# Reordering the last attention units of a fused two-layer kernel, and moving row 0's preparation of the last stage into units 7 to 13

## The chip, the cores and the metric

The kernel runs on all 8 cores of one Trainium2 chip. Each core computes its own 2 of the 16 batch rows; the cores do not talk to each other. The metric is the device time of the slowest core, in microseconds, as the median of several runs. In the profile PE is TensorE, DVE is VectorE, ACT is ScalarE, POOL is GpSimd, SP is the engine that only issues DMAs.

## The reference

The reference is a chain of two adaptive-layernorm blocks over x of 16 x 256 x 128 (float32). Each block has two sublayers of the form x = x + gate * f(layernorm(x) * (1 + scale) + shift), where gate, scale and shift come from a small product of a condition vector. The four f are: a gated linear scan with an output product (SCAN); a feed-forward layer that picks one of 64 columns in each of 8 groups (CHOOSE); causal attention with 16 heads of 64 and rotary embedding (ATTEND); and a low-rank feed-forward layer with GELU (GELU). The change concerns the last two:

```
q, k, v = h @ wq.T, h @ wk.T, h @ wv.T          # 16 heads of 64, T = 256
scores = rope(q) @ rope(k).T * 64 ** -0.5       # causal
out = softmax(scores) @ v
x = x + ga * (out @ wo.T)
h = layernorm(x) * (1 + cb) + sb
x = x + gb * (gelu(h @ U1 @ V1 + b1) @ U2 @ V2 + b2)
```

## The kernel before

Each engine has its own instruction list, written out by hand; semaphores connect them, and each list is executed in its order. A core's 2 rows of 256 tokens are processed stage by stage (SCAN, CHOOSE, ATTEND, GELU), the two rows one behind the other.

**Attention in units.** The 16 heads of 2 rows make 16 units of two heads (UNITS = 16, PAIRS = 8): units 0 to 7 are row 0, units 8 to 15 row 1. A unit u passes through this pipeline:

- TensorE project(u) (L1038) makes q and k of the pair, 12 matmuls at L830 to L832, in the loop step u - 4 (AHEAD = 4).
- VectorE rotate_swap(u) (L472) and rotate_cos(u) (L478), also in the step u - 4; rotate_swap(u) first waits for the addition of unit u - 2.
- GpSimd times_sine(u) (L653, instruction L658), which waits for the swap, and add_turned(u) (L662, instruction L667), which writes qk. GpSimd's own loop is over the unit that it rotates, so its step u lies beside the step u - 4 of the other engines.
- TensorE scores(u) (L1052, matmuls L1064) in the loop step u - 2. It waits for the addition of unit u.
- VectorE row_max(2u) and row_max(2u + 1) (L489; L495, L497), ScalarE exps (L784; L789, L791), VectorE invert(u) (L500), which turns the sums into reciprocals.
- TensorE turn(u) (L1067; L1076, L1079) transposes the probabilities and the reciprocals into banks 4 and 5, ScalarE turned_to_sbuf (L776; L782) copies them out, TensorE weigh(u) (L1082; L1094) multiplies by v into bank 6, VectorE scale_heads(u) (L512; L521) multiplies by the reciprocals into oT, and TensorE project_out(u) (L1109; L1119) adds the pair's share of the output product into bank 7.

The main loop of TensorE (L1149) has in each step u: turn(u), project(u + 4), scores(u + 2), weigh(u), next_values(u), project_out(u - 1). VectorE's loop (L554): scale_heads(u - 1), the swap and cosine of unit u + 4, row_max(2u + 4), invert(u + 1), row_max(2u + 5). ScalarE's: exps(2u + 2), the two copies of unit u, exps(2u + 3). PSUM banks 2, 1, 3 hold scores in turn, bank 0 the projections.

**The last stage.** When row 0's eight units are done, apply_gate (VectorE, at step 9) and add_step (GpSimd, behind the addition of unit 14) make x of row 0. Its layernorm follows: find_stats and find_moments (VectorE, L308 and L313, in step 13), find_rstd (GpSimd, L598; L602), normalise (VectorE, L324, in step 15), to_d_major (TensorE, L860) and modulate (VectorE, L332). Row 1's attention ends in bank 7, is added to x (add_gated, L578) behind row 0's modulate, and goes the same way. GpSimd multiplies the output weights of the last stage by the gate, one 128x512 product for each row (gate_down, L691; L693), and the bias (L700); all of these wait for the fourth gate (gate_done), which VectorE's find_gate(GELU) (L369; L374) makes in step 13. Then come up (L1006), the GELU on ScalarE, down (L1022) and the final additions.

## Time and profile before

| | |
|---|---|
| time, median of 3 runs | 138.32 us (138.04 to 139.29) |
| profiled execution, its time | 137.55 us |
| span of its slowest core (core 1) | 135.8 us |
| spans of the other cores | 129.4 to 135.3 us |
| granted TensorE clock, core 1 and core 0 | 0.975 and 0.922 |
| PE busy | 120.3 us (89%) |
| DVE, POOL, ACT busy | 98.9, 72.8, 71.6 us |
| chain that ended last | PE 66%, DVE 20%, issue 4%, DMA 3%, ACT 2% |

The span runs from the first to the last instruction of the slowest core; the 1.7 us by which the time exceeds it lie around it. All rows of this document are of core 1, the slowest, unless another core is named. Times are microseconds from the start of the core's span. A busy share is an average over stages, so the stages are looked at one by one: attention runs from about 57 to 123 us, the last stage behind it.

### The profile page before, as it was taken

Reading aid. Unit: us, or ns where it says so; the run is one execution under the profiler, and the core shown is the slowest. Engines: PE = TensorE matmul, PEld = TensorE weight load, DVE = VectorE, ACT = ScalarE, POOL = GpSimd, SP = SyncE. Lnnn points to the kernel's source line nnn. Section 1 sums busy time; section 2 is a strip of 40 time slices with the busy share of each in tenths; the row PEclk is TensorE's granted clock in tenths of the full one; section 3 lists DMA queues with packets and bytes.
Section 4 is the critical chain, followed back from the end, with each engine's and each line's share of the span. In section 5 each row is a group of like instructions: output and inputs, shape, how many; then the busy total and the mean of one; then the engine's idle time right before and its main releaser. Section 6 shows DMA issues by size and latency. Waiting matters only on the chain.

```text
span 135.8 us, 2644 instructions; the slowest of 8 cores (129.4 to 135.8 us)
## 1 busy us (share of the span) xinstructions
PE 120.3 (89%) x832; PEld 90.9 (67%) x832; DVE 98.9 (73%) x360; ACT 71.6 (53%) x216; POOL 72.8 (54%) x75
## 2 busy tenths in 40 slices
PE   5979999947977999589999999999999999669892
PEld 2364488733856986367778887788877766558681
DVE  2476725998999497988877797777998876747531
ACT  4014026134451733566778666786667697651440
POOL 5239224694771047959785985556766830432500
PEclk9999999999995599999999999999999999999999
DMA  3780039980000000000000000000000000000011
GB/s 103 150 233 8 1 86 320 290 249 0 0 0 0 0 0 0 5 2 0 0 5 0 5 0 0 5 0 2 0 2 5 0 0 5 0 2 0 0 43 39
DMA packets 3386, 5.30 MB, mean 39 GB/s; under 512 B 789, under 2 KB 2332, under 8 KB 3372
## 3 DMA queue, kind: packets, MB, share of 16 engines
q1 hardware_dynamic: 3132, 5.06, 13.0%
q8 instruction: 7, 0.11, 0.4%
q0 software_dynamic: 96, 0.07, 0.3%
q14 instruction: 7, 0.06, 0.1%
q10 hardware_dynamic: 144, 0.00, 0.1%
HBM read 4.86 MB, written 0.26 MB: 38 GB/s over the span
## 4 chain that ended last, share of the span: by engine, by line
PE 66%; DVE 20%; issue 4%; DMA 3%; ACT 2%; POOL 1%; SPq 1%; POOLq 1%; DVEq 0%; ACTq 0%
PE bank L1094 9%; PE bank L1064 8%; PE bank L1076 7%; DVE xn L328 6%; PE bank L1119 6%; DMA x<-in_x_dram 3%; PE bank L830 3%; PE bank L831 3%; PE bank L832 3%; PE bank L863 3%; PE bank L851 3%; PE bank L1079 3%; PE bank L1034 2%; PE bank L1027 2%; PE bank L886 2%
## 5 line engine op out<-in xcount | busy, mean ns | idle before, releaser
L658 POOL TENSOR_TENSOR rope_b<-rope_s,rope_tab 128x512 f32<-128x512 f32 x16 | 20.5, 1279 | 20.6 <-DVE rope_s L476 20.6
L667 POOL TENSOR_TENSOR qk<-rope_a,rope_b 128x512 f32<-128x512 f32 x15 | 19.2, 1282 | 1.2
L782 ACT ACTIVATE turned<-bank 128x512 f32<-128x512 f32 x32 | 17.4, 596 | 4.2 <-PE bank L1079 4.0
L1094 PE MATMUL bank<-turned,val 128*64 128x256 f32 (+1 forms) x128 | 13.9, 338 | 2.9 <-ACT turned L782 1.8
L791 ACT ACTIVATE probs<-bank,nmax 128x256 f32<-128x256 f32 x32 | 15.4, 480 | 0.0
L602 POOL TENSOR_TENSOR rstd<-var_eps,minus_half 128x2 f32<-128x2 f32 x8 | 5.8, 723 | 17.3 <-DVE var_eps L321 17.3
L789 ACT ACTIVATE probs<-bank,nmax 128x128 f32<-128x128 f32 x32 | 11.8, 370 | 5.8 <-DVE nmax L497 5.8
L1094 PEld LDWEIGHTS bank<-turned,val 128*64 128x64 f32 x128 | 8.1, 136 | 10.2 <-issue 6.7
L497 DVE CUSTOM_DVE_ANT_0 bank<-bank,causal 128x256 f32<-128x256 f32 x32 | 14.9, 465 | 0.0
L1064 PE MATMUL bank<-qk 64*128 64x128 f32 (+1 forms) x128 | 14.8, 350 | 0.0
L1076 PE MATMUL bank<-ident,probs 128*128 128x128 f32 x96 | 13.2, 273 | 0.0
L773 ACT ACTIVATE val<-bank 128x256 f32<-128x256 f32 (+1 forms) x12 | 5.5, 456 | 12.8 <-PE bank L1036 12.7
L328 DVE TENSOR_SCALAR xn<-x,mean_var,rstd 128x128 f32<-128x128 f32 x16 | 11.1, 732 | 1.2 <-POOL rstd L602 1.2
L476 DVE STREAM_SHUFFLE rope_s<-bank 128x512 f32<-128x512 f32 x16 | 11.7, 730 | 0.0
L830 PE MATMUL bank<-h_hi,w_hi 128*128 128x256 f32 x32 | 10.7, 336 | 0.8 <-DVE rope_a L479 0.8
L1076 PEld LDWEIGHTS bank<-ident,probs 128*128 128x128 f32 x96 | 11.0, 141 | 0.3 <-issue 0.3
L495 DVE CUSTOM_DVE_ANT_0 bank<-bank,causal 128x128 f32<-128x128 f32 x32 | 9.5, 296 | 1.9 <-PE bank L1064 1.9
L479 DVE TENSOR_TENSOR rope_a<-bank,rope_tab 128x512 f32<-128x512 f32 x16 | 10.8, 675 | 0.0
L1064 PEld LDWEIGHTS bank<-qk 64*128 64x128 f32 x128 | 8.4, 186 | 2.4 <-issue 0.9
L831 PE MATMUL bank<-h_hi,w_lo 128*128 128x256 f32 x32 | 9.4, 294 | 0.0
L863 PE MATMUL bank<-ident,xn 128*128 128x128 f32 x16 | 4.2, 358 | 5.7 <-DVE xn L328 5.7
L832 PE MATMUL bank<-h_lo,w_hi 128*128 128x256 f32 x32 | 9.3, 290 | 0.0
(142 smaller groups left out, 294.3 us busy)
## 6 DMA issues: line engine op xcount, KB each, us to landing
w_attn<-in_w_attn_dram SPq DMA_DIRECT2D x3, 512.0 KB, 6.6
wmod<-in_wmod_dram SPq DMA_DIRECT2D x4, 192.0 KB, 4.6
w<-in_w_dram SPq DMA_DIRECT2D x2, 256.0 KB, 5.8
rope_tab<-in_rope_dram SPq DMA_DIRECT2D x1, 512.0 KB, 8.5
woT<-in_woT_dram SPq DMA_DIRECT2D x1, 512.0 KB, 9.9
x<-in_x_dram SPq DMA_DIRECT2D x2, 128.0 KB, 3.9
out_dram<-x SPq DMA_DIRECT2D x2, 128.0 KB, 1.7
m<-in_m_dram SPq DMA_DIRECT2D x1, 128.0 KB, 3.8
```

Of the source, the lines that this page charges most:

```text
L328: last = dve.tensor_scalar(xn[:, r, j, :], x[:, i, :], mean_var[:, n, i, 0:1], rstd[:, n, i:i + 1], ALU.subtract, ALU.mult)
L497: dve.tensor_tensor_reduce(s[:, P:3 * P], s[:, P:3 * P], causal[:, :], -1.0, FAR, ALU.add, ALU.min, nmax[:, h % 4, 1:2]).then_inc(nmax_don ...
L658: pool.tensor_tensor(rope_b[:, u % 2, :], rope_s[:, u % 2, :], rope_tab[:, 2:4, :].rearrange("p a t -> p (a t)"), ALU.mult)\
L667: pool.tensor_tensor(qk[:, u % QK_DEPTH, :], rope_a[:, u % 2, :], rope_b[:, u % 2, :], ALU.add)\
L782: act.activation(turned[:, h % 4, :], bank[TURN_BANKS[side]][:, :], ACT.Copy).then_inc(turned_out, 1)
L791: act.activation(probs[:, h % 4, P:3 * P], s[:, P:3 * P], ACT.Exp, bias=nmax[:, h % 4, 1:2], scale=-1.0, accum_out=rsum[:, h % 4, 1:2]).th ...
L830: pe.matmul(psum, w_hi_, m_hi, start=True, stop=False)
L831: pe.matmul(psum, w_lo_, m_hi, start=False, stop=False)
L832: return pe.matmul(psum, w_hi_, m_lo, start=False, stop=True)
L1064: last = pe.matmul(score_bank(h)[:, at], pair[:, queries], pair[:, keys], start=True, stop=True)
L1076: pe.transpose(bank[TURN_BANKS[side]][:, cols], probs[:, h % 4, cols], ident[:, :])
L1094: last = pe.matmul(bank[WEIGH_BANK][side, kt * P:T], val[:, t, kt, head * DH:(head + 1) * DH], turned[:, h % 4, 2 * kt * P:(2 + kt) * P], ...
```

## The change

It has four parts.

1. **Banks and order of unit 15.** turn(15) writes banks 0 and 3 instead of 4 and 5, weigh(15) bank 4 instead of 6. So turn(15) no longer waits for the copies of unit 14, nor weigh(15) for the scale of unit 14. TensorE's loop ends at unit 13, and behind it stand turn(14), project_out(13), turn(15), weigh(14), weigh(15), project_out(14), project_out(15). A new wait ahead of turn(15) is for row 0's h, which is read from bank 0. ScalarE does exps(31) ahead of the copies of unit 14. VectorE does row_max(31) ahead of invert(14).
2. **Row 0's layernorm earlier.** On VectorE find_stats and find_moments move from step 13 to 11, normalise from step 15 to 12, modulate from behind the loop to step 13. On TensorE to_d_major(GELU, 0) moves from behind unit 15 to the end of step 12, into bank 0. On GpSimd add_step moves from behind the addition of unit 14 to behind that of unit 13.
3. **The gate.** VectorE's find_gate(GELU) moves from step 13 to the end of step 7.
4. **The gated weights.** GpSimd's gate_down(0), with its waits for gate_done and the product, moves behind its step 9, gate_down(1) behind its step 11, the two bias products behind its step 13.

```diff
+LAST_TURN_BANKS = (0, 3)
+LAST_WEIGH_BANK = 4
...
+        def turn_bank(u, side):
+            return bank[(LAST_TURN_BANKS if u == UNITS - 1 else TURN_BANKS)[side]]
...
# VectorE
-            for u in range(UNITS):
+            for u in range(UNITS - 1):
...
                 if u + 2 < UNITS:
                     row_max(2 * u + 4)
-                if u + 1 < UNITS:
-                    invert(u + 1)
-                if u + 2 < UNITS:
+                if u == UNITS - 3:
                     row_max(2 * u + 5)
-                if u == UNITS - 3:
+                invert(u + 1)
+                if u < UNITS - 3:
+                    row_max(2 * u + 5)
+                if u == PAIRS - 1:
+                    find_gate(GELU)
+                if u == UNITS - 5:
                     dve.wait_ge(each["x"][0], nth("x", ATTEND))
                     find_stats(GELU, 0)
                     find_moments(GELU, 0)
-                    find_gate(GELU)
-                if u == UNITS - 1:
+                if u == UNITS - 4:
                     normalise(GELU, 0)
+                if u == UNITS - 3:
+                    modulate(GELU, 0, bank[0][:, 0:T], (h_hi, hT))
+            scale_heads(UNITS - 2)
             scale_heads(UNITS - 1)
-            modulate(GELU, 0, bank[4][:, 0:T], (h_hi, hT))
...
# GpSimd
-                if u == UNITS - 2:
+                if u == PAIRS + 1:
+                    pool.wait_ge(gate_done, GELU + 1)
+                    pool.wait_ge(uv2_copied, 1)
+                    gate_down(0)
+                if u == PAIRS + 3:
+                    gate_down(last_row)
+                if u == PAIRS + 5:
                     add_step(pool, ATTEND, 0)
+                    for r in range(ROWS):
+                        pool.tensor_tensor(b2_gated[:, r, :], b2[:, :], gate[0:1, GELU, r, :], ALU.mult)\
+                            .then_inc(b2_gate_in, 1)
             find_rstd(GELU, 0)
-            pool.wait_ge(gate_done, GELU + 1)
-            pool.wait_ge(uv2_copied, 1)
-            for r in range(ROWS):
-                pool.tensor_tensor(b2_gated[:, r, :], b2[:, :], gate[0:1, GELU, r, :], ALU.mult).then_inc(b2_gate_in, 1)
-            gate_down(0)
             find_low(pool, GELU, 0)
             find_rstd(GELU, last_row)
-            gate_down(last_row)
...
# ScalarE
+                if u == UNITS - 2:
+                    exps(2 * u + 3)
                 turned_to_sbuf(u, 0)
                 turned_to_sbuf(u, 1)
-                if u + 1 < UNITS:
+                if u < UNITS - 2:
                     exps(2 * u + 3)
...
# TensorE
-            for u in range(UNITS):
+            for u in range(UNITS - 2):
...
                 if u >= 1:
                     project_out(u - 1)
-            to_d_major(GELU, 0, halves(bank[4]))
+                if u == UNITS - 4:
+                    to_d_major(GELU, 0, halves(bank[0]))
+            turn(UNITS - 2)
+            project_out(UNITS - 3)
+            pe.wait_ge(each["h"][0], nth("h", GELU))
+            turn(UNITS - 1)
+            weigh(UNITS - 2)
+            weigh(UNITS - 1)
+            project_out(UNITS - 2)
             project_out(UNITS - 1)
```

The instruction lists at three places show the moves. First GpSimd, from the sine product of unit 8 on (rope_b is the sine product, qk the addition, w_attn<-uv2,gate is gate_down). Before, units 8, 9 and 10 follow each other:

```order
L658 TENSOR_TENSOR rope_b<-rope_s,rope_tab 128x512
L667 TENSOR_TENSOR qk<-rope_a,rope_b 128x512
L658 TENSOR_TENSOR rope_b<-rope_s,rope_tab 128x512
L667 TENSOR_TENSOR qk<-rope_a,rope_b 128x512
L658 TENSOR_TENSOR rope_b<-rope_s,rope_tab 128x512
L667 TENSOR_TENSOR qk<-rope_a,rope_b 128x512
```

Now, with units 8 to 11:

```order
L672 TENSOR_TENSOR rope_b<-rope_s,rope_tab 128x512
L681 TENSOR_TENSOR qk<-rope_a,rope_b 128x512
L672 TENSOR_TENSOR rope_b<-rope_s,rope_tab 128x512
L681 TENSOR_TENSOR qk<-rope_a,rope_b 128x512
L686 TENSOR_TENSOR w_attn<-uv2,gate 128x512
L672 TENSOR_TENSOR rope_b<-rope_s,rope_tab 128x512
L681 TENSOR_TENSOR qk<-rope_a,rope_b 128x512
L672 TENSOR_TENSOR rope_b<-rope_s,rope_tab 128x512
L681 TENSOR_TENSOR qk<-rope_a,rope_b 128x512
L686 TENSOR_TENSOR w_attn<-uv2,gate 128x512
```

gate_down(0) stands between the addition of unit 9 and the sine product of unit 10, gate_down(1) behind the addition of unit 11. The gate for which gate_down(0) waits is made on VectorE, between the row maxima of head 19 (bank 1) and scale_heads(7) (oT). Before:

```order
L495 ISA bank1,nmax<-bank1,causal 128x128
L495 ISA nmax 128x1
L497 ISA bank1,nmax<-bank1,causal 128x256
L497 ISA nmax 128x1
L521 TENSOR_TENSOR oT<-bank6,turned 128x256
L476 STREAM_SHUFFLE rope_s<-bank0 128x512
```

Now:

```order
L505 ISA bank1,nmax<-bank1,causal 128x128
L505 ISA nmax 128x1
L507 ISA bank1,nmax<-bank1,causal 128x256
L507 ISA nmax 128x1
L384 SCALAR_TENSOR_TENSOR gate<-gate_size,gate_sign 128x256
L531 TENSOR_TENSOR oT<-bank6,turned 128x256
L486 STREAM_SHUFFLE rope_s<-bank0 128x512
```

The gate is ahead of scale_heads(7) and of the swap of unit 12 (rope_s). The second place is TensorE at the end of loop step 12: weigh(12) in bank 6, project_out(11) in bank 7, then turn(13) in banks 4 and 5. Before:

```order
L1094 MATMUL bank6<-turned,val 64x256 x2
L1094 MATMUL bank6<-turned,val 64x128 x2
L1119 MATMUL bank7<-w_attn,oT 128x128 x2
L1076 MATMUL bank4<-ident,probs 128x128 x3
L1076 MATMUL bank5<-ident,probs 128x128 x3
L1079 MATMUL bank4<-ident,inv_wide 128x128
L1079 MATMUL bank5<-ident,inv_wide 128x128
L1064 MATMUL bank2<-qk 128x128
L1064 MATMUL bank1<-qk 128x128
L1064 MATMUL bank2<-qk 128x256
L1064 MATMUL bank1<-qk 128x256
```

Now:

```order
L1112 MATMUL bank6<-turned,val 64x256 x2
L1112 MATMUL bank6<-turned,val 64x128 x2
L1137 MATMUL bank7<-w_attn,oT 128x128 x2
L881 MATMUL bank0<-ident,xn 128x128 x2
L1094 MATMUL bank4<-ident,probs 128x128 x3
L1094 MATMUL bank5<-ident,probs 128x128 x3
L1097 MATMUL bank4<-ident,inv_wide 128x128
L1097 MATMUL bank5<-ident,inv_wide 128x128
L1082 MATMUL bank2<-qk 128x128
L1082 MATMUL bank1<-qk 128x128
L1082 MATMUL bank2<-qk 128x256
L1082 MATMUL bank1<-qk 128x256
```

The transpose of row 0's xn into bank 0 has come in ahead of turn(13). The third place is TensorE's end of attention, from weigh(14) to project_out(15). Before:

```order
L1094 MATMUL bank6<-turned,val 64x256 x2
L1094 MATMUL bank6<-turned,val 64x128 x2
L1119 MATMUL bank7<-w_attn,oT 128x128 x2
L1076 MATMUL bank4<-ident,probs 128x128 x3
L1076 MATMUL bank5<-ident,probs 128x128 x3
L1079 MATMUL bank4<-ident,inv_wide 128x128
L1079 MATMUL bank5<-ident,inv_wide 128x128
L1094 MATMUL bank6<-turned,val 64x256 x2
L1094 MATMUL bank6<-turned,val 64x128 x2
L1119 MATMUL bank7<-w_attn,oT 128x128 x2
L863 MATMUL bank4<-ident,xn 128x128 x2
L1119 MATMUL bank7<-w_attn,oT 128x128 x2
```

Now, from turn(15):

```order
L1094 MATMUL bank0<-ident,probs 128x128 x3
L1094 MATMUL bank3<-ident,probs 128x128 x3
L1097 MATMUL bank0<-ident,inv_wide 128x128
L1097 MATMUL bank3<-ident,inv_wide 128x128
L1112 MATMUL bank6<-turned,val 64x256 x2
L1112 MATMUL bank6<-turned,val 64x128 x2
L1112 MATMUL bank4<-turned,val 64x256 x2
L1112 MATMUL bank4<-turned,val 64x128 x2
L1137 MATMUL bank7<-w_attn,oT 128x128 x4
L1037 MATMUL bank6<-b2_gated,ones 128x256
L1029 MATMUL bank0<-h_hi,uv1_hi 128x256
L1029 MATMUL bank0<-h_hi,uv1_lo 128x256
```

turn(15) is now in banks 0 and 3 and ahead of weigh(14), weigh(15) in bank 4 follows weigh(14) at once, and the transpose that stood between the last two project_outs is gone.

## Rows read from the trace of the kernel before

**Rows 1.** Windows of core 1: window and its length, busy PE PEld DVE ACT POOL, PEclk, DMA.

```profile
92.00:109.00 17.00, 17.00 (x153) 13.73 (x148) 14.76 (x69) 12.03 (x44) 11.97 (x11) 1.00 0.01 2
109.00:118.00 9.00, 7.24 (x64) 5.42 (x64) 6.54 (x35) 7.13 (x27) 1.71 (x3) 1.00 0.01 2
...
```

**Rows 2.** Timeline of GpSimd: start us, us, engine line op, idle before and its releaser.

```profile
75.91 1.28 POOL L667 TENSOR_TENSOR qk<-rope_a,rope_b 128x512 f32<-128x512 f32 x1
77.14 1.28 POOL L684 TENSOR_TENSOR w_attn<-woT,gate 128x512 f32<-128x512 f32 x1
...
84.33 1.28 POOL L667 TENSOR_TENSOR qk<-rope_a,rope_b 128x512 f32<-128x512 f32 x1
87.21 1.28 POOL L658 TENSOR_TENSOR rope_b<-rope_s,rope_tab 128x512 f32<-128x512 f32 x1 [1.60 <-DVE rope_s L476]
88.56 1.28 POOL L667 TENSOR_TENSOR qk<-rope_a,rope_b 128x512 f32<-128x512 f32 x1
...
105.98 0.74 POOL L296 TENSOR_TENSOR x<-x,step 128x256 f32<-128x256 f32 x1
...
117.98 0.86 POOL L700 TENSOR_TENSOR b_gated<-b,gate 1x128 f32<-1x128 f32 x2
...
```

**Rows 3.** Timeline of all engines around scores(10), 93.3 to 96 us.

```profile
93.57 0.42 DVE L521 TENSOR_TENSOR oT<-bank,turned 128x256 f32<-128x256 f32 x1
...
94.72 0.93 PE L1064 MATMUL bank<-qk 64*128 64x128 f32 x8
...
94.84 0.73 DVE L476 STREAM_SHUFFLE rope_s<-bank 128x512 f32<-128x512 f32 x1
...
95.64 1.27 POOL L658 TENSOR_TENSOR rope_b<-rope_s,rope_tab 128x512 f32<-128x512 f32 x1 [1.58 <-DVE rope_s L476]
...
```

**Rows 4.** Windows of core 0, 42 to 46 us.

```profile
42.00:46.00 4.00, 3.84 (x21) 3.32 (x21) 2.59 (x6) 1.66 (x3) 0.00 (x0) 0.57 0.00 0
...
```

**Rows 5.** Windows of core 1, 41 to 47 us.

```profile
41.00:47.00 6.00, 5.33 (x26) 4.74 (x27) 3.86 (x10) 2.82 (x4) 0.28 (x1) 0.50 0.00 0
...
```

**Rows 6.** Windows of core 0 behind its last matmul.

```profile
134.60:135.20 0.60, 0.00 (x0) 0.00 (x0) 0.00 (x0) 0.00 (x0) 0.00 (x0) 0.54 0.00 0
...
```

**Rows 7.** Timeline of VectorE, 20.3 to 21 us.

```profile
20.57 0.60 DVE L328 TENSOR_SCALAR xn<-x,mean_var,rstd 128x128 f32<-128x128 f32 x2
```

**Rows 8.** Windows of core 1 over the same stretch.

```profile
20.50:21.20 0.70, 0.70 (x5) 0.70 (x5) 0.70 (x4) 0.00 (x0) 0.00 (x0) 1.00 1.17 345
...
```

**Rows 9.** Timeline of all engines, 112 to 129 us.

```profile
112.11 0.82 PE L1076 MATMUL bank<-ident,probs 128*128 128x128 f32 x6
...
112.60 0.42 DVE L521 TENSOR_TENSOR oT<-bank,turned 128x256 f32<-128x256 f32 x1
...
116.15 0.48 DVE L310 BATCH_NORM_STATS2 stats<-x 128x6 f32<-128x128 f32 x2
...
117.03 0.42 DVE L374 SCALAR_TENSOR_TENSOR gate<-gate_size,gate_sign 128x256 f32<-128x256 f32 x1
...
117.85 0.87 PE L1094 MATMUL bank<-turned,val 128*64 128x256 f32 x8 [1.16 <-DVE oT L521]
...
121.39 0.87 PE L1094 MATMUL bank<-turned,val 128*64 128x256 f32 x8 [1.16 <-ACT turned L782]
...
122.96 0.61 PE L1119 MATMUL bank<-w_attn,oT 128*128 128x128 f32 x4
...
124.14 0.41 DVE L584 TENSOR_TENSOR x<-x,bank 128x256 f32<-128x256 f32 x1
...
126.30 1.26 POOL L693 TENSOR_TENSOR w_attn<-uv,gate 128x512 f32<-128x512 f32 x1
126.37 1.53 DVE L328 TENSOR_SCALAR xn<-x,mean_var,rstd 128x128 f32<-128x128 f32 x2 [0.80 <-POOL rstd L602]
...
126.40 1.16 PE L1027 MATMUL bank<-w_attn,hid 128*128 128x128 f32 x8
...
127.95 0.44 PE L863 MATMUL bank<-ident,xn 128*128 128x128 f32 x2 [0.39 <-DVE xn L328]
...
```

More of the change, by code:

```diff
@@ L243, in score_bank, with weigh_bank @@
             return bank[SCORE_BANKS[h % 3]]
+        def turn_bank(u, side):
+            return bank[(LAST_TURN_BANKS if u == UNITS - 1 else TURN_BANKS)[side]]
+        def weigh_bank(u):
+            return bank[LAST_WEIGH_BANK if u == UNITS - 1 else WEIGH_BANK]
         def project_bank(u):
@@ L521, in scale_heads @@
                 dve.tensor_tensor(oT[:, u % 2, :].rearrange("p (j t) -> p j t", j=NT),
-                                  bank[WEIGH_BANK][:, 0:T].rearrange("p (j t) -> p j t", j=NT),
+                                  weigh_bank(u)[:, 0:T].rearrange("p (j t) -> p j t", j=NT),
                                   turned[:, heads, 3 * P:4 * P], ALU.mult).then_inc(oT_out, 1)
@@ L668, in add_turned, with gate_down @@
                     .then_inc(added_by_pool, 1)
+            def gate_down(r):
+                pool.tensor_tensor(uv2_gated[:, r, :, :], uv2[:, :, :],
+                                   gate[:, GELU, r, :].unsqueeze(1).to_broadcast([P, FC, D]), ALU.mult)\
+                    .then_inc(uv2_gate_in, 1)
             pool.wait_ge(s_attn_c, 32)
@@ L686, in _ @@
                                        ALU.mult).then_inc(woT_gate_in, 1)
-                if u == UNITS - 2:
+                if u == PAIRS + 1:
[5 more added lines that the diff above has]
+                if u == PAIRS + 5:
                     add_step(pool, ATTEND, 0)
+                    for r in range(ROWS):
+                        pool.tensor_tensor(b2_gated[:, r, :], b2[:, :], gate[0:1, GELU, r, :], ALU.mult)\
+                            .then_inc(b2_gate_in, 1)
             find_rstd(GELU, 0)
-            def gate_down(r):
-                pool.tensor_tensor(uv2_gated[:, r, :, :], uv2[:, :, :],
-                                   gate[:, GELU, r, :].unsqueeze(1).to_broadcast([P, FC, D]), ALU.mult)\
-                    .then_inc(uv2_gate_in, 1)
-            pool.wait_ge(gate_done, GELU + 1)
-            pool.wait_ge(uv2_copied, 1)
-            for r in range(ROWS):
-                pool.tensor_tensor(b2_gated[:, r, :], b2[:, :], gate[0:1, GELU, r, :], ALU.mult).then_inc(b2_gate_in, 1)
-            gate_down(0)
             find_low(pool, GELU, 0)
             find_rstd(GELU, last_row)
-            gate_down(last_row)
         @block.scalar
@@ L781, in turned_to_sbuf @@
                     act.wait_ge(oT_out, u - 1)
-                act.activation(turned[:, h % 4, :], bank[TURN_BANKS[side]][:, :], ACT.Copy).then_inc(turned_out, 1)
+                act.activation(turned[:, h % 4, :], turn_bank(u, side)[:, :], ACT.Copy).then_inc(turned_out, 1)
             def exps(h):
@@ L1067, in turn @@
             def turn(u):
-                if u >= 1:
+                if 1 <= u < UNITS - 1:
                     pe.wait_ge(turned_out, 2 * u)
@@ L1075, in turn @@
                         cols = slice(blk * P, (blk + 1) * P)
-                        pe.transpose(bank[TURN_BANKS[side]][:, cols], probs[:, h % 4, cols], ident[:, :])
+                        pe.transpose(turn_bank(u, side)[:, cols], probs[:, h % 4, cols], ident[:, :])
                 pe.wait_ge(inv_done, u + 1)
                 for j in range(NT):
-                    pe.transpose(bank[TURN_BANKS[j]][:, 3 * P:4 * P], inv_wide[:, u % 2, j, :], ident[:, :])\
+                    pe.transpose(turn_bank(u, j)[:, 3 * P:4 * P], inv_wide[:, u % 2, j, :], ident[:, :])\
                       .then_inc(turned_ps, 1)
@@ L1085, in weigh @@
                     pe.wait_ge(L[ATTEND]["v"][t], PAIRS if t else 4)
-                if u >= 1:
+                if 1 <= u < UNITS - 1:
                     pe.wait_ge(oT_out, u)
@@ L1093, in weigh @@
                         side, head = slice((h % 2) * DH, (h % 2 + 1) * DH), h % H
-                        last = pe.matmul(bank[WEIGH_BANK][side, kt * P:T], val[:, t, kt, head * DH:(head + 1) * DH],
+                        last = pe.matmul(weigh_bank(u)[side, kt * P:T], val[:, t, kt, head * DH:(head + 1) * DH],
                                          turned[:, h % 4, 2 * kt * P:(2 + kt) * P], start=(kt == 0), stop=(kt == 1),
```

## The prediction

> **What bounds the kernel now.** I read the windows by stage first, then the chain of waits from 88 us to the end, then the timeline of each engine around the moved steps. From 92 to 109 us TensorE is busy 17.00 of 17.00 us at full clock [rows 1]: units 8 to 11 are bound by TensorE and the other engines have slack. From 109 to 118 us it is busy 7.24 of 9, so 1.76 us are open: here each unit waits for a scale on VectorE or a copy on ScalarE, for instance 1.16 us ahead of weigh(14) and 1.16 us ahead of weigh(15) [rows 1, 9]. After the last project_out the chain runs through row 1's addition, its statistics, normalise and the last stage. So a delay in units 8 to 11 is paid in full if it is longer than GpSimd's lead, and a gain in the tail is real only on the chain.
>
> **A new wait on GpSimd, in unit 8 (the largest term).** GpSimd works four units ahead. Its last addition of unit 9 is the row at 84.33 us, that of unit 10 the row at 88.56 us [rows 2]. The change puts gate_down(0) behind the addition of unit 9, and it begins with a wait for the fourth gate. VectorE makes that gate (find_gate(GELU)) now at the end of its loop step u = 7, between the row maxima of head 19 and scale_heads(7). In the trace of before scale_heads(7) starts at 93.57 us [rows 3]; it is the last scale ahead of the swap of unit 12. So GpSimd, free at 84.33 + 1.28 = 85.61 us, stands until 93.57 + 0.42 (the gate's duration [rows 9]) + 0.07 (from the end of a VectorE step to the start on GpSimd; VectorE's swap at 94.84 to 95.57, GpSimd's next step 95.64 [rows 3]) = 94.06 us. Queued behind it are the sine product and the addition of unit 10, which before ran at 87.21 and 88.56 us [rows 2]. The 0.42 stays uncontended since GpSimd is idle while it waits.
>
> What follows on GpSimd, each by its row: gate_down(0) has the form of the 128x512 products that are there; from the addition at 75.91 to the product behind it at 77.14 is 1.23 us, from a sine product to its addition 88.56 - 87.21 = 1.35 us, and the addition itself is 1.28 us [rows 2]. So the addition of unit 10 ends at 94.06 + 1.23 + 1.35 + 1.28 = 97.92 us, where before it ended at 89.84. scores(10) on TensorE waits for it, and TensorE's queue is in order: it started at 94.72 us [rows 3], so the lead was 4.88 us, the delay is 8.08 us, and 3.2 us of it are paid; with the hop 97.98 - 94.72 = 3.26 us. Everything in TensorE's queue behind scores(10) (weigh(8), project_out(7), turn(9)) stands too, as does VectorE's swap of unit 12, which waits for the same addition and was at 94.84 us. TensorE is the bound there, so nothing gives it back. I take **+3.3 us**. The bounds: 2.8 if GpSimd's steps run closer together than in these rows, 3.8 if the gate waits for VectorE's read of the maxima and a slower hop.
>
> Afterwards GpSimd has work queued: by the same pitches the additions of units 11, 12, 13 and 14 end about 100.5, 104.3, 106.9 and 111.1 us, with gate_down(1), the addition to x (0.74) and the two bias products (0.86 together [rows 2]) between them, and their scores, moved by 3.3, come at about 101.9, 105.8, 109.7 and 112.8 us. No second wait of this kind.
>
> **The clock behind the gap.** TensorE then stands 3.2 us in a place where it never stood. At the end of the kernel core 0 shows a granted clock of 0.54 from 134.6 us on, 2 us after its last matmul [rows 6]; of the eight cores six fell within 2.7 us of their last matmul, two had not fallen when the trace ended. Once down, core 0 worked at the lower level inside 42 to 46 us (a mean of 0.57 over 4 us [rows 4], so some 3.4 us at 0.50, which is 1.2 GHz; 1.00 is 2.4), and core 1 the whole of 41 to 47 us [rows 5]. If the clock falls 2.0 to 2.7 us into the gap and stays down 3.4 us, 2.2 to 2.8 us of TensorE's work behind the gap run at half speed and lose half: 1.1 to 1.4 us, and as this stage is TensorE's, they are paid. I take **+1.3 us**; the bounds are 0 (no fall) and 3 (a stretch as long as core 1's). The Trainium skill (TensorE: Matmul & The Clock Gate, section "HAM oscillation — how this bites in real kernels") says that when matmuls come in bursts with long waits between them, the array is back at half rate when the next burst begins. By that rule the sum is the one with the 1.3 us; if the clock held through the gap, it would be the first rival's.
>
> **The tail, where the change gains.** Times here are those of before, without the 3.3 us.
> - Unit 11: statistics of row 0 (two bn_stats, two aggregates, one addition) come ahead of scale_heads(11). They take 117.03 - 116.15 = 0.88 us [rows 9]; VectorE waits for scores(14) right behind that scale, and weigh(12) had 0.3 us of waiting for ScalarE's copies, so little is left: I cost it at nothing, 0.3 at most.
> - Unit 12: normalise runs before scale_heads(12), so from 112.60 us [rows 9]. Beside an idle GpSimd the pair takes 0.60 us [rows 7, 8]: xn at 113.20. TensorE has to_d_major(GELU, 0) ahead of turn(13), which started at 112.11 [rows 9]: it now waits and transposes (two transposes, 0.2) until about 113.5. **A new wait, +1.4 us.**
> - Units 13 to 15: turn(15) has banks 0 and 3 and stands ahead of weigh(14), exps(31) ahead of the copies, weigh(15) has bank 4. The two waits of 1.16 us [rows 9] become a wait of project_out(13) for scale_heads(13), which stands behind the maxima of head 31 and modulate, and one of weigh(15) for the copies of unit 15. Each lies between 0 and 1.16; I take 0.5 each, so 2.3 - 1.0 = **-1.3 us**. weigh(15) starts about where it did, 121.4 us. Behind it the transpose between the last two project_outs is gone: -0.1 on the last one, which ended at 122.96 + 0.61 = 123.57 [rows 9].
> - Row 1's addition started at 124.14, behind modulate of row 0 [rows 9]; now modulate is long done, and it starts at about 123.5: **-0.6 us**. up(0) too is no longer behind h and starts 0.6 earlier.
> - Row 1's normalise took 1.53 us beside gate_down(1), which ran from 126.30 to 127.56 [rows 9]; with that product in unit 11 the pair takes 0.60 [rows 7]: **-0.9 us**.
> - That makes -1.5, but TensorE does the first half of down(0) ahead of row 1's transpose: 1.0 us from 126.40 [rows 9], from 125.8 now, to 126.8, and the transpose was at 127.95. So the gain at it is **1.2 us**, and what follows is unchanged. Bounds of the tail: 0 (if the two waits shrink less) and 1.7.
>
> **Sum.** Profiled execution: span 135.8, time 137.55 us; 137.55 + 3.3 + 1.3 - 1.2 = 140.95. That execution is 0.77 us under the median of the three runs, 138.32; the same difference on it gives 138.32 + 3.4 = **141.7 us**, +2.5%.
>
> **The rivals.**
> - The clock holds through the gap: 138.32 + 3.3 - 1.2 = 140.4 us. For it: the two cores whose clock had not fallen 2.7 us after their last matmul. Against: the six others, and that the time is that of the slowest core.
> - The tail gives nothing: the new wait of 1.4 us at to_d_major(GELU, 0) is kept because ScalarE and VectorE hold units 14 and 15 as before: 138.32 + 3.3 + 1.3 = 142.9 us. For it: the last units are a chain across three engines. Against: the 0.9 us of normalise and the 0.6 us of modulate lie behind them.
> - The lower clock stays twice as long: 138.32 + 3.3 + 3.0 - 1.2 = 143.4 us.
> - The other side, faster: the gate is there before GpSimd's lead is used up, so gate_down costs only its own 1.23 us twice in GpSimd's idle time, and the tail alone is left: 138.32 - 1.2 = 137.1 us, down to 136.6. It decides by the gate's end: later than 94.72 - 1.28 - 1.35 - 1.23 - 0.14 (two hops), about 90.7 us, and TensorE waits. By [rows 2, 3] it ends at 94.0, and VectorE's list has the whole of its steps 5 to 7 between the swap of unit 9 and the gate; so this would need my unit numbers to be off by one.
>
> **How the numbers follow.** The forecast 0.46; clock holds 0.25; tail nothing 0.12; long stretch 0.11; no stall 0.06. The range 139.8 to 143.6 takes in the clock-holds case with its bound of the stall, and the two slow ones; it leaves out the sixth of the chance that lies below and above. A measurement of this kernel tells about 1% (1.4 us) from no change. Only the last rival lies within 1% or below, and a small stall with no fall of the clock touches it: faster 0.02, within 1% 0.07, slower 0.91.
>
> **What would show it.** After: GpSimd idle for some 8.4 us ahead of gate_down(0), released by VectorE's gate; TensorE idle 3.2 us ahead of scores(10), released by GpSimd's addition; a granted clock of 0.50 for some 2 to 3 us of the following work; TensorE waiting about 1.2 us for xn ahead of turn(13); row 1's normalise at 0.60 us, with row 1's addition right behind project_out(15). Wrong if scores(10) starts without a wait, or if the distance from weigh(15) to the end is not shorter than the 14.4 us of before by some 1.2.

## The result and the profile after

The changed kernel takes **143.13 us** (median of 4 runs, 142.09 to 143.31); the kernel before took 138.62 us beside it on the same chip (4 runs, 138.04 to 139.29). The ratio is **1.034**, 95% interval 1.026 to 1.043: slower by 3.5 to 5.9 us. The forecast was 141.7 with a range of 139.8 to 143.6. In this document a median is of all executions, a ratio of the undisturbed ones alone (those of the faster of the chip's two states), so it can differ a little from the quotient of two medians.

All rows after are of core 7, the slowest, unless another core is named. Spans and mean granted clock of that core and of core 3, which comes up below:

```profile
core 3: 133.3 us, clock 0.949
...
core 7: 141.4 us, clock 0.952
```

**The loss.** First the timeline of GpSimd (start us, us, engine line op, idle before and its releaser):

```profile
86.17 1.28 POOL L681 TENSOR_TENSOR qk<-rope_a,rope_b 128x512 f32<-128x512 f32 x1
95.89 1.29 POOL L686 TENSOR_TENSOR w_attn<-uv,gate 128x512 f32<-128x512 f32 x1 [8.44 <-DVE gate L384]
97.13 1.27 POOL L672 TENSOR_TENSOR rope_b<-rope_s,rope_tab 128x512 f32<-128x512 f32 x1
98.48 1.26 POOL L681 TENSOR_TENSOR qk<-rope_a,rope_b 128x512 f32<-128x512 f32 x1
```

gate_down(0) stands 8.44 us for VectorE's gate. Behind it in the queue are the sine product and the addition of unit 10; both run without a wait of their own and end at 99.74. What that does to TensorE, in its timeline:

```profile
92.33 0.93 PE L1082 MATMUL bank<-qk 64*128 64x128 f32 x8
99.79 1.65 PE L1082 MATMUL bank<-qk 64*128 64x128 f32 x8 [3.17 <-POOL qk L681]
```

scores(9) starts at 92.33. The pitch of a unit in this stage is 4.22 us (before, scores(10) at 94.72 [rows 3] followed scores(9) by that much), so scores(10) was due at 96.55 and comes 3.24 late. The wait is 3.17 us on all eight cores.

The windows behind the gap (window, its length, busy PE PEld DVE ACT POOL, granted clock, DMA):

```profile
96.00:98.00 2.00, 0.62 (x6) 0.42 (x4) 0.15 (x1) 1.75 (x6) 2.00 (x2) 1.00 0.00 0
98.00:100.00 2.00, 0.21 (x2) 0.21 (x4) 0.00 (x0) 0.00 (x0) 1.92 (x3) 0.89 0.00 0
100.00:102.00 2.00, 2.00 (x12) 1.16 (x14) 1.79 (x6) 0.00 (x0) 1.92 (x2) 0.50 0.01 4
102.00:104.00 2.00, 2.00 (x18) 1.48 (x15) 1.90 (x11) 0.91 (x4) 2.00 (x3) 0.76 0.00 0
104.00:106.00 2.00, 2.00 (x21) 1.54 (x19) 0.90 (x4) 1.60 (x5) 1.92 (x2) 1.00 0.05 12
```

The clock is at 1.00 (2.4 GHz) when TensorE runs dry, at 0.50 (1.2 GHz) when it starts again, and back at 1.00 from about 103 on. From scores(10) to weigh(12) it takes 117.30 - 99.79 = 17.51 us; before it was 16.04, from 94.72 [rows 3] to weigh(12):

```profile
110.76 0.87 PE L1094 MATMUL bank<-turned,val 128*64 128x256 f32 x8 [0.30 <-ACT turned L782]
```

So this stretch is 1.47 us longer, and TensorE is busy all through it but for some 0.3 us ahead of weigh(12), before and now. Not all of it is the clock's: gap_filled, below, leaves about 1.3 for the clock and 0.2 for steps of VectorE that the wait has made late. On core 3 the clock stayed low far longer:

```profile
90.00:92.00 2.00, 1.84 (x10) 1.19 (x12) 1.42 (x4) 0.00 (x0) 1.92 (x3) 0.50 0.02 4
92.00:94.00 2.00, 2.00 (x11) 1.29 (x10) 1.96 (x12) 0.92 (x4) 2.00 (x3) 0.50 0.00 0
94.00:96.00 2.00, 2.00 (x12) 2.00 (x11) 0.45 (x2) 0.03 (x1) 1.92 (x2) 0.50 0.04 8
```

There the same stretch takes 109.22 - 90.16 = 19.06 us, 3.0 more than before; that core is not the slowest. On the other seven it takes 17.49 to 17.63.

**The tail.** Timeline of TensorE, the lines that answer to [rows 9]:

```profile
117.30 0.87 PE L1112 MATMUL bank<-turned,val 128*64 128x256 f32 x8 [0.33 <-DVE oT L531]
...
119.77 0.44 PE L881 MATMUL bank<-ident,xn 128*128 128x128 f32 x2 [0.95 <-DVE xn L338]
...
122.24 0.87 PE L1112 MATMUL bank<-turned,val 128*64 128x256 f32 x8 [0.30 <-ACT turned L798]
...
125.13 0.71 PE L1137 MATMUL bank<-w_attn,oT 128*128 128x128 f32 x4 [0.51 <-DVE oT L531]
...
127.78 0.87 PE L1112 MATMUL bank<-turned,val 128*64 128x256 f32 x8 [0.26 <-ACT turned L798]
128.58 1.31 PE L1137 MATMUL bank<-w_attn,oT 128*128 128x128 f32 x8
129.82 0.69 PE L1037 MATMUL bank<-b_gated,ones 1*128 1x256 f32 x2
130.44 0.39 PE L1029 MATMUL bank<-h_hi,uv_hi 128*128 128x256 f32 x1
...
132.69 1.16 PE L1045 MATMUL bank<-w_attn,hid 128*128 128x128 f32 x8
133.68 0.38 PE L881 MATMUL bank<-ident,xn 128*128 128x128 f32 x2
```

And VectorE's for row 1:

```profile
129.93 0.42 DVE L598 TENSOR_TENSOR x<-x,bank 128x256 f32<-128x256 f32 x1 [0.80 <-PE bank L1137]
...
132.15 0.60 DVE L338 TENSOR_SCALAR xn<-x,mean_var,rstd 128x128 f32<-128x128 f32 x2 [0.80 <-POOL rstd L616]
```

The two waits of 1.16 [rows 9] are now 0.51 and 0.26; a new one of 0.95 stands ahead of the transposes of row 0's xn; row 1's normalise takes 0.60 where it took 1.53 [rows 9]. The cores of one execution start attention at different times (scores(0) lies between 46.8 and 53.2 us in the profile before, between 45.4 and 55.0 in the changed one), but the distances behind weigh(12) repeat within 0.04 us from core to core, so from here on they are read instead of times (in us; down(1) is TensorE's last group of matmuls):

| | weigh(12) to weigh(15) | weigh(15) to up(0) | up(0) to row 1's transposes | weigh(12) to down(1) |
|---|---|---|---|---|
| before | 10.63 | 2.73 | 3.83 | 20.34 |
| changed | 10.48 | 2.66 | 3.24 | 19.45 |
| product_late | 10.48 | 2.66 | 3.31 | 19.59 |
| old_end_order | 12.02 | 2.65 | 3.23 | 20.98 |
| product_one_later | 10.26 | 2.66 | 3.24 | 19.22 |
| turn_xn_later | 9.09 | 2.66 | 3.24 | 18.05 |
| bias_in_gap | 9.38 | 1.86 | 3.23 | 17.53 |

(Core 7 for the changed kernel, core 1 for the others. gate_early's are those of the changed kernel.) The tail thus gives 0.89 us. From weigh(15) to the end of the core's span it is now 141.4 - 127.78 = 13.6 us where it was 14.4: 0.8 shorter, and not the 1.2 that the prediction had set as its test.

Where the time went, on the two profiled executions (137.55 us before, 143.31 changed, a difference of 5.76): 3.24 for the stall, 1.47 for the stretch behind it (the clock and the late steps), -0.89 for the tail, 3.8 in all. Another 1.83 lies ahead of the change: core 7's scores(9) started at 92.33, core 1's before at 90.50, and their first scores stood as far apart (54.99 against 53.15). The program ahead of that point is the same in both kernels, and in the thirteen profiles of this case, whatever the kernel, the last core's first scores lie anywhere between 48.7 and 55.0; so I take this part for the scatter with which attention starts, not for the change. Some 0.1 us lies outside of these stretches. The 3.8 lies inside the measured 3.5 to 5.9.

### The profile page after: what moved, and what is told of

It reads as the page before. It is cut to its first block, busy times and chain, and to the rows that moved or that the text cites. A ratio compares the mean times of both kernels' runs of the same rounds, so it can differ in the third digit from the quotient of the medians.

```text
span 141.4 us, 2643 instructions; the slowest of 8 cores (133.3 to 141.4 us)
## 1 busy us (share of the span) xinstructions
PE 123.6 (87%) x832; PEld 92.9 (66%) x832; DVE 97.3 (69%) x360; ACT 71.8 (51%) x216; POOL 72.5 (51%) x75
## 4 chain that ended last, share of the span: by engine, by line
PE 63%; DVE 15%; issue 10%; POOL 4%; DMA 4%; ACT 2%; SPq 1%; POOLq 0%; ACTq 0%; DVEq 0%
PE bank L1112 7%; PE bank L1082 7%; DVE xn L338 5%; PE bank L1094 5%; PE bank L1137 5%; PE bank L983 4%; DMA x<-in_x_dram 4%; PE bank L1045 3%; PE bank L869 3%; PE bank L848 3%; PE bank L850 2%; PE bank L849 2%; PE bank L881 2%; PE bank L1097 2%; POOL qk L681 2%
## 5 line engine op out<-in xcount | busy, mean ns | idle before, releaser
L1082 PE MATMUL bank<-qk 64*128 64x128 f32 (+1 forms) x128 | 15.5, 363 | 3.2 <-POOL qk L681 3.2
L1112 PE MATMUL bank<-turned,val 128*64 128x256 f32 (+1 forms) x128 | 14.6, 351 | 0.9 <-ACT turned L798 0.6
L338 DVE TENSOR_SCALAR xn<-x,mean_var,rstd 128x128 f32<-128x128 f32 x16 | 9.7, 649 | 1.2 <-POOL rstd L616 1.2
```

The source lines that it names most:

```text
L338: last = dve.tensor_scalar(xn[:, r, j, :], x[:, i, :], mean_var[:, n, i, 0:1], rstd[:, n, i:i + 1], ALU.subtract, ALU.mult)
L1082: last = pe.matmul(score_bank(h)[:, at], pair[:, queries], pair[:, keys], start=True, stop=True)
L1112: last = pe.matmul(weigh_bank(u)[side, kt * P:T], val[:, t, kt, head * DH:(head + 1) * DH], turned[:, h % 4, 2 * kt * P:(2 + kt) * P], sta ...
```

## The experiments

My theory: two edits make the whole loss, the gate at VectorE's step 7 and the product that waits for it on GpSimd; the price is what the wait leaves of GpSimd's lead of 4.88 us, and the clock adds to it. The main rivals: the loss grows with GpSimd's idle time whether or not the lead covers it; the fall of the clock costs nothing; the tail gave nothing. Where no ratio is given below, there is no interval for it, and the argument goes by the trace.

**wait_alone.** The kernel before with those two edits only:

```diff
+                if u == PAIRS - 1:
+                    find_gate(GELU)
                 if u == UNITS - 3:
...
-                    find_gate(GELU)
...
+                if u == PAIRS + 1:
+                    pool.wait_ge(gate_done, GELU + 1)
+                    pool.wait_ge(uv2_copied, 1)
+                    gate_down(0)
...
-            gate_down(0)
             find_low(pool, GELU, 0)
```

> The kernel before with two edits only: the gate at the end of VectorE's step 7, and gate_down(0) with its waits behind GpSimd's step 9. The end of attention and row 0's layernorm are as before. Theory: the whole loss and none of the gain: TensorE waits 3.2 us at scores(10), the lower clock costs 1.5 us of the work behind it: 138.6 + 4.7 = 143.3 us, ratio 1.034. VectorE has the gate's 0.3 us less in step 13, where it is on the chain: 143.0 to 143.3. Rival (part of the loss lies in the reordered end): 141 to 142.

Measured: 142.93 us (5 runs), ratio 1.030, 1.026 to 1.035, before 138.98. Timelines of GpSimd and TensorE on its core 7:

```profile
87.31 1.28 POOL L673 TENSOR_TENSOR w_attn<-uv,gate 128x512 f32<-128x512 f32 x1 [8.45 <-DVE gate L374]
...
91.20 1.37 PE L1066 MATMUL bank<-qk 64*128 64x128 f32 x8 [3.17 <-POOL qk L668]
```

The same 8.45 and 3.17, and 17.60 us from scores(10) to weigh(12). The two edits alone make the loss. All distances of the tail are those of before. By the rows this kernel should be 0.9 us slower than the changed one, as it has the loss without the gain; the medians, 142.93 and 143.13, don't show that, so they scatter by about as much. The profiled execution took only 138.78 us (the five went up to 143.9): none of its cores began attention later than 48.7 us. Its slowest core is core 5, where the same stretch takes 19.03 us, as on core 3 of the changed kernel.

**gate_early.** The changed kernel with the gate back where nothing waits for it, ahead of VectorE's attention steps:

```diff
             find_gate(ATTEND)
+            find_gate(GELU)
...
-                if u == PAIRS - 1:
-                    find_gate(GELU)
```

> The changed kernel with one line moved: VectorE makes the fourth gate right behind the third, ahead of the attention loop, instead of at the end of loop step 7. Theory (the loss is the wait of gate_down(0) for that gate, and the clock that falls in the gap): no idle time of GpSimd ahead of gate_down(0) beyond its usual wait, scores(10) without a wait, full clock from unit 8 to 13, and what is left is the tail's gain: 138.6 - 0.9 = 137.7 us, ratio 0.993. Rival A (the two 1.3 us products in GpSimd's list themselves are too much for it): scores(10) or scores(12) still wait, time 139 to 141. Rival B (the loss is in the reordered end): about 142 to 143, as changed.

Measured: 138.04 us (12 runs), ratio 0.992, 0.983 to 1.000, before 138.98. Measured a second time, as **gate_early_again**:

> The same kernel as gate_early, run once more beside the three that differ from it in one place each. Theory (the whole loss is the wait for the fourth gate and the clock behind it): ratio to the kernel before 0.985 to 1.000 again; no wait of scores(10) for GpSimd; from the start of weigh(12) to row 0's last addition 21.4 to 21.7 us, as in the changed kernel (21.51), against 22.40 before. Rival (the tail gave nothing, the small gain is scatter): the ratio's interval lies round 1.00 and the stretch is 22.2 or more.

Measured: 137.63 us (10 runs), ratio 0.992, 0.988 to 0.997, before 138.71. Timeline of GpSimd on core 1 of the second run, and TensorE's scores(10):

```profile
84.66 1.28 POOL L680 TENSOR_TENSOR qk<-rope_a,rope_b 128x512 f32<-128x512 f32 x1
85.90 1.28 POOL L685 TENSOR_TENSOR w_attn<-uv,gate 128x512 f32<-128x512 f32 x1
87.52 1.27 POOL L671 TENSOR_TENSOR rope_b<-rope_s,rope_tab 128x512 f32<-128x512 f32 x1 [0.35 <-DVE rope_s L486]
88.87 1.27 POOL L680 TENSOR_TENSOR qk<-rope_a,rope_b 128x512 f32<-128x512 f32 x1
...
95.04 0.93 PE L1081 MATMUL bank<-qk 64*128 64x128 f32 x8
```

The product lies in what was idle time of GpSimd, the addition of unit 10 ends at 90.14 and scores(10) runs 4.9 us later with no wait. So it is not the product itself that costs, but its wait for the gate. From scores(10) to weigh(12) it takes 16.07 us. What is left of the change is its tail: the gain of 0.8% (0.3 to 1.2% by the second interval) fits the 0.89 us of the table.

**gate_step6.** The changed kernel with the gate one step earlier, at the end of VectorE's step 6:

```diff
-                if u == PAIRS - 1:
+                if u == PAIRS - 2:
                     find_gate(GELU)
```

> The changed kernel with the gate at the end of loop step 6 instead of 7, so 4.2 us earlier. By the lead worked out in the prediction (no wait if the gate ends before about 90.7 us on the clock of the kernel before; in step 6 it ends at about 89.8) GpSimd still stands about 4.2 us ahead of gate_down(0), but the addition of unit 10 ends about 1.0 us before scores(10) needs it: no wait on TensorE, 137.7 us, as with the early gate. Rival (the cost grows with GpSimd's idle time, not from a threshold): half of the loss stays, about 140.5 us.

Measured: 138.01 us (4 runs, 133.02 to 138.79), before 138.98. The profiled execution is the one of 133.02, in which no core began attention later than 49.4 us. On core 2, its slowest, the wait is

```profile
86.12 1.28 POOL L686 TENSOR_TENSOR w_attn<-uv,gate 128x512 f32<-128x512 f32 x1 [4.23 <-DVE gate L384]
```

4.23 us long, and it costs nothing: the addition of unit 10 ends at 89.99, scores(10) starts at 91.00 without a wait. So it is a threshold, as the theory has it, and not a cost in proportion to GpSimd's idle time.

**product_one_later.** The threshold from its other side: the gate stays at step 7, and the product goes behind the rotation of unit 10:

```diff
-                if u == PAIRS + 1:
+                if u == PAIRS + 2:
                     pool.wait_ge(gate_done, GELU + 1)
```

> The changed kernel with the fourth gate left behind VectorE's step 7, but GpSimd's product for row 0 (with its wait for that gate) one unit later, behind the rotation of unit 10 in place of unit 9. Theory (what decides is which rotation stands behind the waiting product, and its lead): GpSimd reaches the product 4.2 us later and waits 4.2 us in place of 8.4; the addition of unit 11 then ends 1.0 us before scores(11) is due (in core 1 of the changed kernel: gate at 89.9, product 1.27, sine 1.26 and addition 1.28 with 0.1 between, so 93.8, and scores(11) due at 94.8). No wait of TensorE for qk, no fall of the clock there, ratio to the kernel before 0.985 to 1.000, 4 to 5 us less than the changed kernel. Rival (what costs is the wait of GpSimd itself, or VectorE's gate inside step 7): half of the loss stays, a ratio near 1.017.

Measured: 138.15 us (12 runs), ratio 0.995, 0.985 to 1.006, before 138.20. GpSimd, then scores(11), on core 1:

```profile
94.38 1.29 POOL L686 TENSOR_TENSOR w_attn<-uv,gate 128x512 f32<-128x512 f32 x1 [4.23 <-DVE gate L384]
95.62 1.28 POOL L672 TENSOR_TENSOR rope_b<-rope_s,rope_tab 128x512 f32<-128x512 f32 x1
96.98 1.28 POOL L681 TENSOR_TENSOR qk<-rope_a,rope_b 128x512 f32<-128x512 f32 x1
...
98.92 0.93 PE L1082 MATMUL bank<-qk 64*128 64x128 f32 x8
```

The addition ends 98.26, 0.66 us ahead of scores(11) (I had expected 1.0). No wait, and a granted clock of 1.00 in every window from 85 to 105. So the wait for the same gate costs 4.7 us where it stands ahead of the rotation of unit 10, and no wait of TensorE for qk where it stands ahead of that of unit 11. It did cost 0.4 us elsewhere, which I hadn't foreseen (0.65 more from scores(10) to weigh(12), 0.23 less behind it): see the last section.

**gap_filled.** The changed kernel with 13 matmuls whose result nobody reads, ahead of scores(10) and behind a wait for their bank to be free:

```diff
+                if u == PAIRS:
+                    pe.wait_ge(exp_done, 2 * (u + 2) - 1)
+                    keep_warm(SCORE_BANKS[2 * (u + 2) % 3], 13)
                 if u + 2 < UNITS:
                     scores(u + 2)
```

> The changed kernel, with 13 matmuls of 512 columns on a filler tile, in a free score bank, put into TensorE's list ahead of scores(10): about 2.9 us of work that nothing uses, inside the gap of 3.2 us. Theory (the gap costs 3.2 us by itself and the lower clock behind it 1.5 us): the clock stays at 1.00, the gap is still there in time, and the time is 143.1 - 1.5 = 141.6 us, 1.0 to 1.5 us under the changed kernel. Rival (the lower clock costs nothing since other engines set the pace behind the gap): 143.1 us with the clock at 1.00.

Measured: 141.85 us (6 runs, 139.54 to 153.68), before 138.98. The stall remains, filled up to 0.36 us, and the clock does not fall. Timeline of TensorE, then the windows, core 1:

```profile
97.40 0.93 PE L1082 MATMUL bank<-qk 64*128 64x128 f32 x8 [0.36 <-POOL qk L681]
```

```profile
96.00:98.00 2.00, 1.64 (x13) 0.82 (x11) 0.16 (x2) 0.00 (x0) 1.92 (x3) 1.00 0.00 0
98.00:100.00 2.00, 2.00 (x20) 1.43 (x17) 1.96 (x9) 0.16 (x1) 1.92 (x3) 1.00 0.01 4
```

From scores(10) to weigh(12) it takes 16.24 us on every core (within 0.01), where it was 17.49 to 17.63 on seven cores of the changed kernel and 16.07 in gate_early: the clock's share is 1.3 to 1.4 us, 0.17 is paid for the wait even at full clock, and it is the idle time that lowers the clock.

**product_late.** gate_early with the second product where it stood before:

```diff
-                if u == PAIRS + 3:
-                    gate_down(last_row)
...
             find_rstd(GELU, last_row)
+            gate_down(last_row)
```

> gate_early with GpSimd's second product of W_down and gate back behind row 1's rstd, as it stood before. Theory: VectorE's normalise of row 1 is shut out by the product again and takes 1.5 us in place of 0.60; the transposes of row 1's xn then wait 0.1 to 0.3 us for it where they waited for nothing, since TensorE was 0.6 us behind it, so 0.1 to 0.4 us more than gate_early. Rival (the 0.6 against 1.53 us was the chance of one execution, or has to do with other traffic): the normalise still takes 0.60 and nothing moves.

Measured: 137.61 us (12 runs), beside gate_early's 137.63. On core 1:

```profile
120.59 1.26 POOL L685 TENSOR_TENSOR w_attn<-uv,gate 128x512 f32<-128x512 f32 x1
120.66 1.54 DVE L338 TENSOR_SCALAR xn<-x,mean_var,rstd 128x128 f32<-128x128 f32 x2 [0.80 <-POOL rstd L615]
```

The normalise is long again, 1.54 against 0.60, whenever the product runs beside it; so that is no chance of one execution. But of the 0.94 us only 0.14 reach down(1) (19.59 against 19.45), and row 1's transposes come 0.07 later: the low end of what was expected.

**old_end_order.** gate_early with the old order of the last units, and the old banks:

```diff
-            for u in range(UNITS - 2):
+            for u in range(UNITS):
                 turn(u)
...
-            turn(UNITS - 2)
-            project_out(UNITS - 3)
-            pe.wait_ge(each["h"][0], nth("h", GELU))
-            turn(UNITS - 1)
-            weigh(UNITS - 2)
-            weigh(UNITS - 1)
-            project_out(UNITS - 2)
```

> gate_early with the order of the last units and their banks as before (turn(15) behind weigh(14) in banks 4 and 5, weigh(15) in bank 6, exps and row maxima in their old order); row 0's input still comes from the early xn. Theory: the two waits of 1.16 us ahead of weigh(14) and weigh(15) are back in place of 0.51 and 0.26, so weigh(12) to weigh(15) takes 1.2 to 1.4 us more than gate_early's 10.48, that is 11.7 to 11.9; up(0) then comes as much later: a ratio near 1.001, 1.2 to 1.4 us over gate_early. Rival (the reorder gave nothing and all of the tail's gain is the early xn): weigh(12) to weigh(15) stays at 10.5.

Measured: 139.28 us (6 runs), before 138.20. Timeline of TensorE, core 1, weigh(14) and weigh(15):

```profile
120.53 0.87 PE L1107 MATMUL bank<-turned,val 128*64 128x256 f32 x8 [1.16 <-ACT turned L795]
124.08 0.87 PE L1107 MATMUL bank<-turned,val 128*64 128x256 f32 x8 [1.16 <-ACT turned L795]
```

Both waits are back and the stretch is 12.02 - 10.48 = 1.54 us longer, a little more than the 1.2 to 1.4 expected. Beside the 10.63 of before it also isolates the early input of row 0: 12.02 - 10.63 = 1.39 us of loss, which the reorder's 1.54 just repays. The time is 0.8% above before, where a ratio near 1.001 was expected; of these 1.1 us the rows show 0.64 (20.98 against 20.34).

**turn_xn_later.** gate_early with the transposes of row 0's xn one step later:

```diff
                 if u + 2 < UNITS:
                     scores(u + 2)
+                if u == UNITS - 3:
+                    to_d_major(GELU, 0, halves(bank[0]))
...
-                if u == UNITS - 4:
-                    to_d_major(GELU, 0, halves(bank[0]))
```

> gate_early with the transposes of row 0's modulated input issued one step later, between scores(15) and weigh(13). Theory: TensorE reached them 0.95 us too early in step 12, and in step 13 it stood idle 0.30 us ahead of weigh(13) anyway, so the wait of 0.95 goes and weigh(12) to weigh(15) shrinks from 10.48 to between 9.5 and 10.0: 0.5 to 0.95 us less than gate_early, a ratio near 0.987. Rival (VectorE's chain of oT and of the maxima sets the pace of the last steps): the waits ahead of weigh(13) and project_out(13) grow by what the wait for xn loses, and the time stays at gate_early's.

Measured: 137.11 us (6 runs, 134.69 to 147.64), beside gate_early's 137.63; the times don't settle it, the trace does. weigh(12) to weigh(15) takes 9.09, 1.4 us less than gate_early's on all eight cores, more than expected. Core 7:

```profile
113.75 0.93 PE L1081 MATMUL bank<-qk 64*128 64x128 f32 x8
114.61 0.44 PE L880 MATMUL bank<-ident,xn 128*128 128x128 f32 x2
114.98 0.87 PE L1111 MATMUL bank<-turned,val 128*64 128x256 f32 x8
```

weigh(13) follows at once, 3.54 us behind weigh(12), the pace of the other units: the transposes lie wholly in a time in which TensorE waited for ScalarE's copies. So not only the wait of 0.95 goes but the work itself is hidden.

**bias_in_gap.** turn_xn_later with row 0's bias ahead of weigh(15) (its bank exchanged with row 1's):

```diff
-DOWN_Y = (6, 5)
+DOWN_Y = (5, 6)
...
             weigh(UNITS - 2)
+            down_bias(0)
             weigh(UNITS - 1)
...
-            down_bias(0)
             up(0)
```

> turn_xn_later with row 0's down_bias moved from ahead of up(0) to between weigh(14) and weigh(15). Theory: it takes 0.69 us ahead of up(0) in the changed kernel, and 0.26 of this fits into the wait ahead of weigh(15) for ScalarE; the addition of row 0 then comes as much later as is not hidden, but up(0) itself waits for nothing: weigh(15) to up(0) shrinks from 2.66 to about 2.0, weigh(14) to weigh(15) grows by 0.4; 0.2 to 0.3 us less in all. Rival (up(0) waits for GpSimd's addition or ScalarE instead): up(0) shows a new wait of 0.3 or more and nothing is gained.

Measured: 136.42 us (6 runs), ratio 0.984, 0.977 to 0.991, before 138.71. weigh(15) comes 0.29 later, up(0) follows it 0.80 sooner, down(1) starts 0.5 sooner than in turn_xn_later, more than expected. up(0) shows no wait. Core 1, weigh(15) and up(0):

```profile
113.96 0.87 PE L1111 MATMUL bank<-turned,val 128*64 128x256 f32 x8
115.82 0.36 PE L1028 MATMUL bank<-h_hi,uv_hi 128*128 128x256 f32 x1
```

Measured a second time, as **bias_in_gap_again**:

> The same kernel as bias_in_gap once more, for a second interval beside old_end_order: ratio to the kernel before 0.98 to 0.988, last matmul group starts 17.54 us behind weigh(12) where it is 20.34 before, so 2.8 us less than before in the tail and nothing elsewhere. Rival (its gain was the chip's scatter): a ratio of 0.99 or more.

Measured: 135.91 us (7 runs), ratio 0.987, 0.979 to 0.995, before 138.20. This version beats both kernels, by some 1.5% against before and by 5% or so against the changed one. Its tail is 2.8 us shorter than before; of these the medians show 2.3 both times.

## Why the prediction was right, and which step of the tail failed

**The wait on GpSimd, +3.3: right.** 8.44 us of idle time (8.4 forecast), 3.17 us of TensorE idle (3.2), scores(10) 3.24 late. wait_alone shows that these two edits make it, gate_step6 and product_one_later that the lead decides. No second wait of this kind came, as forecast.

**The clock, +1.3: right on the slowest core.** It fell within the gap, 0.2 us ahead of scores(10), and TensorE worked at the lower level until about 103, for 3.2 us where 2.2 to 2.8 were forecast. gap_filled shows the cause and prices it at 1.3 to 1.4; the other 0.2 of the 1.47 I had not foreseen. The Trainium skill (TensorE: Matmul & The Clock Gate, section "HAM oscillation — how this bites in real kernels") tells that after a long wait the array starts its next burst at half rate; the trace agrees on five of the eight cores, with 0.50 behind a gap of 3.17 us, while on cores 0, 1 and 6 the clock fell only 0.2 to 0.6 us after scores(10) had begun, at about the same price (17.6 us to weigh(12)). The rival of a long stretch came true on core 3, with 3.0 us, the value of its bound. That it had no effect is luck: that core was the first to start attention, and on core 7 it would have carried this execution past the range (143.31 + 19.06 - 17.51 = 144.9).

**The tail, -1.2: right in sign, too large; it was -0.89.** By its steps:
- Unit 11, 0 to 0.3 for the statistics: right, 0.03. weigh(12) waits 0.33 for the scale where it waited 0.30 for the copies.
- Unit 12, +1.4: right, 1.39 by old_end_order (0.95 of wait, the rest the transposes).
- The reorder, -1.3: it gave -1.54; I had put each of the two waits that stay at 0.5, and they were 0.51 and 0.26.
- Row 1's addition 0.6 earlier behind weigh(15): right, 2.15 us instead of 2.75.
- Row 1's normalise 1.53 to 0.60: right in size, but worth only 0.14 at down(1), as product_late shows. The prediction had seen the limit, the first half of down(0).
- **"up(0) too is no longer behind h and starts 0.6 earlier": this step failed.** From weigh(15) it starts 0.07 earlier, 2.66 against 2.73, and that is the transpose which is gone. up(0) needs h, but it did not stand for h in the kernel before either. The bias (L1019, down_bias) and up(0) of row 0 there, with VectorE's h:

```profile
123.23 0.54 DVE L337 TENSOR_SCALAR h_hi<-bank,modT 128x256 fp32r<-128x256 f32 x1 [0.51 <-PE bank L863]
123.50 0.69 PE L1019 MATMUL bank<-b_gated,ones 1*128 1x256 f32 x2
124.12 0.38 PE L1011 MATMUL bank<-h_hi,uv_hi 128*128 128x256 f32 x1
```

h_hi, which the first matmuls of up(0) read, was there at 123.77, and TensorE, which worked off project_out(15) and row 0's down_bias without a pause, came to up(0) only at 124.12. Both still stand ahead of it. bias_in_gap shows that it is this queue that sets up(0): with down_bias out of the way it follows weigh(15) after 1.86 us. So the limit that I had named, the first half of down(0), moved by 0.22 from weigh(12) (0.15 from the units, 0.07 here) and not by 0.6, and the gain behind it ended at 0.89 in place of 1.2. By its own test, 1.2 us from weigh(15) to the end, the prediction of the tail was wrong: that distance shrank by 0.8.

**The sum** was +3.4, the parts measured +3.8: 0.2 more behind the stall, the tail's gain 0.3 less, the stall 0.1 less. The median differs by 4.5, with an interval of 3.5 to 5.9; what of this is more than 3.8 no experiment tells from the scatter with which attention starts. By the time alone, 143.13, two rivals lie closer than the forecast of 141.7: no gain in the tail (142.9) and the long stretch (143.4). It is the rows that decide against them, with 0.89 us gained in the tail and 3.4 us of low clock on the slowest core.

## What to carry to other kernels

Ahead of every wait that is put into an in-order queue, write down the end of the awaited step, the steps queued behind the wait, and when each of them is due; while the lead covered it a wait of 4.2 us cost nothing here, and of the wait of 8.4 us the 3.2 us past the lead were paid in full, with the clock on top. If a step can't be made earlier, move the waiting one behind the next item that is due: one unit here was worth 4.3 us by the rows from scores(10) to down(1). And an engine that seems to wait for an input may merely be working off its own queue in that time; the wait is worth only what stays idle once that work is counted.

## What the runs showed of the hardware

- An idle gap of 3.17 us dropped the granted clock to 0.50 on all eight cores, in the changed kernel and in wait_alone, between 0.5 us ahead of scores(10) and 0.6 us behind its start; the same gap filled up to 0.36 us left it at 1.00 on all eight. How long it stayed low differed between cores with the same gap: by the window means 3.4 us on seven cores of the changed kernel and 6.8 us on core 3, and in wait_alone 3.4 us on seven and 6.8 us on core 5. Each time the core with the long stretch was the one whose clock had fallen first, 0.41 and 0.47 us ahead of scores(10). No run shows why.
- GpSimd's work holds up small VectorE steps too. In product_one_later the additions came later and one lay beside VectorE's var_eps (core 1):

```profile
110.09 1.26 POOL L681 TENSOR_TENSOR qk<-rope_a,rope_b 128x512 f32<-128x512 f32 x1
110.54 0.84 DVE L331 TENSOR_SCALAR var_eps<-mean_var 128x2 f32<-128x2 f32 x1
111.29 0.41 DVE L531 TENSOR_TENSOR oT<-bank,turned 128x256 f32<-128x256 f32 x1
```

A step that takes 0.17 us on 128x2 elements took 0.84 and ended within 0.03 us of GpSimd's addition; the scale behind it came later by as much, and weigh(12) waited 0.98 us in place of 0.33. That the addition is the cause is read from the coinciding ends; no run moves it away alone. The Trainium skill (SBUF — State Buffer, section "Who interferes with whom") tells of a port pair that the two engines share and that one holds against the other for a whole instruction; the trace agrees, here and in the 1.54 against 0.60 us of row 1's normalise, which product_late brings back by moving GpSimd's product alone.
